# Bias of the experts as one stacked fp32r product for each half of the batch, and a router with 16 columns

### What is the reference?

```python
mla_out = ao @ o_w + o_b
probs = softmax(mla_out @ router_w + router_b)
topw, topi = top_k(probs, 2)
topw = topw / (topw.sum(-1, keepdims=True) + 1e-08)
combine = sum(one_hot(topi, 8) * topw[..., None], axis=-2)
h1 = gelu(einsum('bsd,edf->ebsf', mla_out, w1) + b1)
h2 = einsum('ebsf,efd->ebsd', h1, w2) + b2[:, None, None, :]
moe_out = einsum('bse,ebsd->bsd', combine, h2)
return hs + 0.3 * moe_out
```

### What was edited?

Three parts and a new plan.

The bias. b2s becomes a tile of 96 partitions and 512 columns: three blocks of 32 partitions, in each 4 sequences times 8 experts, and a block diagonal by sequence, so that one product serves four sequences. Blocks 0 and 1 hold the high part of b2, block 2 the low part. Against them stand, in comb3, the high part of comb, its low part, and its high part again. GpSimd clears the raw tile (it lies in the storage of sc, which is free until the second cross attention), SyncE fills it by twelve DMAs of 8 partitions, VectorE splits it behind the first router. comb3 is made by two VectorE operations behind combine. The transpose is one of 96 rows instead of four of 8, the copy to combT has 96 partitions and 128 columns instead of 8 and 512, and the bias product is one of fp32r with 512 columns.

The router. rwo has two times 8 columns, high and low part, without zeros (woT2 has the folded weights in both sets of partitions), and multiplies ao2, in fp32r. VectorE adds the two groups of 8 columns. The router now waits for ao2_ok and not for the DMA.

The plan. Nearly all stages keep their neighbours, but most are shifted by a few places; the diff shows the first line of each table. There is one warm more (46 for 45), and two "hot".

```diff
-        rwo = sb("rwo", [P, E0])
+        rwo = sb("rwo", [P, 2, E0], FP32R)
+        woT2 = sb("woT2", [D, LANES, 2, GROUPS * KPH])
...
-        combT = sb("combT", [E0, NHALF, T])
+        NB = HALF * E0
+        comb3 = sb("comb3", [P, NHALF, 3, NB], FP32R)
+        combT = sb("combT", [3 * NB, NHALF, S], FP32R)
+        b2raw = sc[0][0:3 * NB, :, :].rearrange("p b c -> p (b c)")[:, 0:HALF * D]
...
-        b2s = sb("b2s", [E0, D])
+        b2s = sb("b2s", [3 * NB, HALF * D], FP32R)
...
-            z_sel:0 warm:1 z_msp warm:3 a_q:0 warm:1 a_k spare warm:2 a_v:0 warm:5 p1_ctx:0 warm:2 p1_stats:0 warm:1 a_q:1
...
+            a_v:0 warm:1 a_k warm:1 b2l warm:2 a_q:0 warm:1 a_q:1 warm:4 z_sel:0 warm:1 p1_parts:1 z_q:0 p1_stats:0 warm:1 spare
...
-            sp.dma_start(b2s[:, :], b2).then_inc(s["w2_in"], 16)
...
+            def load_b2():
+
+                sp.wait_ge(s["power_ok"], 2)
+                for r in range(0, 3 * NB, E0):
+                    b = r // E0 % HALF
+                    sp.dma_start(b2raw[r:r + E0, b * D:(b + 1) * D], b2).then_inc(s["w2_in"], 16)
...
             def constants():
+                pool.memset(b2raw[:, :], 0.0)
...
+                for a in range(2):
+                    act.activation(woT2[:, :, a, :].rearrange("p j (g v) -> p j g v", v=KPH),
+                                   ps[:, 0, 0:LAT].rearrange("p (g j v) -> p j g v", g=GROUPS, v=KPH), ACT.Copy)
...
-                act.activation(combT[:, h, :], ps[0:E0, (7, 4)[h], :], ACT.Copy).then_inc(s["cT_ok"], 1)
+                act.activation(combT[:, h, :], ps[0:3 * NB, (7, 4)[h], 0:S], ACT.Copy).then_inc(s["cT_ok"], 1)
...
-                dve.tensor_scalar(rwo[:, :], ps[:, 4, 0:E0], upper[:, 0:1], None, ALU.mult)
+                a = did(dve.tensor_copy(rwo[:, 0, :], ps[:, 4, 0:E0]))
+                after(a)
+                dve.tensor_tensor(out=rwo[:, 1, :], in0=ps[:, 4, 0:E0], in1=rwo[:, 0, :].bitcast(FP32), op=ALU.subtract)
...
-                    a = did(dve.tensor_tensor(out=pb[:, hs, :], in0=v, in1=bias[:, :].unsqueeze(1).to_broadcast([P, HALF, E0]), op=ALU.add))
+                    a = did(dve.tensor_tensor(out=pb[:, hs, :], in0=v[:, :, 0:E0], in1=bias[:, :].unsqueeze(1).to_broadcast([P, HALF, E0]), op=ALU.add))
+                    after(a)
+                    a = did(dve.tensor_tensor(out=pb[:, hs, :], in0=v[:, :, E0:2 * E0], in1=pb[:, hs, :], op=ALU.add))
...
+                if h == 0:
+                    dve.wait_ge(s["w2_in"], 16 * (1 + 3 * HALF))
+                    a = did(dve.tensor_copy(b2s[:, :], b2raw[:, :]))
+                    after(a)
+                    r = slice(2 * NB, 3 * NB)
+                    dve.tensor_tensor(out=b2s[r, :], in0=b2raw[r, :], in1=b2s[r, :].bitcast(FP32), op=ALU.subtract)
...
+                dve.wait_ge(s["comb_ok"], 2 * h + 1)
+                vals = comb[:, hs, :].rearrange("p b e -> p (b e)")
+                a = did(dve.tensor_copy(comb3[:, h, 0:3:2, :], vals.unsqueeze(1).to_broadcast([P, 2, NB])))
+                after(a)
+                dve.tensor_tensor(out=comb3[:, h, 1, :], in0=vals, in1=comb3[:, h, 0, :].bitcast(FP32), op=ALU.subtract).then_inc(s["comb_ok"], 1)
...
-                mm(ps[:, 4, 0:E0], woT[:, :, :, :].rearrange("p j a x -> p (j a x)"), rw[:, :])
+                mm(ps[:, 4, 0:E0], woT2[:, :, :, :].rearrange("p j a x -> p (j a x)"), rw[:, :])
...
-                pe.wait_ge(s["aod_in"], 16 * LANES * (h + 1))
+                pe.wait_ge(s["ao2_ok"], h + 1)
+                pe.wait_ge(s["rwo_ok"], 1)
                 pe.wait_ge(s["ln_ok"], BATCH if h else HALF + 1)
                 for n in range(HALF):
-                    last = mm(ps[:, 4, n * E0:(n + 1) * E0], aoT[:, h, n * S:(n + 1) * S], rwo[:, :])
+                    last = mm(ps[:, 4, n * 2 * E0:(n + 1) * 2 * E0], ao2[:, h, n * S:(n + 1) * S], rwo[:, :, :].rearrange("p a e -> p (a e)"))
...
-                for n in range(HALF):
-                    last = nc.tensor.transpose(ps[0:E0, (7, 4)[h], n * S:(n + 1) * S], comb[:, h * HALF + n, :], ident[:, :])
-                last.then_inc(s["cT_ps"], 1)
+                nc.tensor.transpose(ps[0:3 * NB, (7, 4)[h], 0:S], comb3[:, h, :, :].rearrange("p r c -> p (r c)").bitcast(FP32),
+                                    ident[:, :]).then_inc(s["cT_ps"], 1)
...
-                for n in range(HALF):
-                    last = mm(ps[:, 5, n * D:(n + 1) * D], combT[:, h, n * S:(n + 1) * S], b2s[:, :])
-                last.then_inc(s["b2_ps"], 1)
+                mm(ps[:, 5, :], combT[:, h, :], b2s[:, :]).then_inc(s["b2_ps"], 1)
```

More of the change, by code:

```diff
@@ L313, in build @@
-            av:0,3 s2:1,1 ctxw:0 s1:2,0 msp:1 s1:2,1 s1:2,2 s2:1,2 s1:2,3 fr un:0 av:1,0 a_q:3 s1:3,0 s1:3,1 av:1,1 av:1,2 mT:2
-            s1:3,2 s2:1,3 da:0 s1:3,3 den:0 s2:2,0 mrow:1 s1:4,0 s2:2,1 un:1 av:1,3 msp:2 norm:0 mrow:2 av:2,0 s2:2,2 ctxw:1
-            s1:4,1 s2:2,3 mT:3 den:1 s1:4,2 msp:3 un:2 av:2,1 av:2,2 av:2,3 mrow:3 norm:1 s2:3,0 s2:3,1 msp:4 msp:5 s1:4,3 mrow:4
-            den:2 s1:5,0 s2:3,2 s2:3,3 un:3 norm:2 s1:5,1 av:3,0 s1:5,2 mrow:5 av:3,1 av:3,2 av:3,3 s1:5,3 s1:6,0 norm:3 mT:4
@@ L317, in build @@
-            msp:6 s1:6,1 w1:0 den:3 s2:4,0 s2:4,1 s1:6,2 mT:5 av:4,0 s2:4,2 s2:4,3 s1:6,3 av:4,1 av:4,2 s2:5,0 s2:5,1 un:4 av:4,3
-            mT:6 dw:1 s2:5,2 s1:7,0 mrow:6 s1:7,1 ao2:0 av:5,0 msp:7 av:5,1 den:4 s2:5,3 s1:7,2 mrow:7 s1:7,3 s2:6,0 router:0
-            s2:6,1 un:5 av:5,2 av:5,3 s2:6,2 p4_ctx:0 w1:1 mT:7 av:6,0 norm:4 av:6,1 combine:0 s2:6,3 av:6,2 s2:7,0 s2:7,1 un:6
-            den:5 av:6,3 av:7,0 s2:7,2 s2:7,3 fb p4_ctx:1 den:6 av:7,1 av:7,2 un:7 av:7,3 cT:0 den:7 gelu:0,0 norm:5 x2_init:0
@@ L321, in build @@
-            norm:6 m1:0,0,0 gelu:0,1 m1:0,0,1 norm:7 b2:0 m1:0,1,0 m1:0,1,1 w1:2 gelu:0,2 acc:0,0 m1:0,2,0 m2:0,0 m2:0,1 m1:0,2,1
-            gelu:0,3 m1:0,3,0 m1:0,3,1 acc:0,1 router:1 acc:0,2 w1:3 combine:1 m1:0,4,0 gelu:0,4 m2:0,2 m2:0,3 m1:0,4,1 m1:0,5,0
-            m1:0,5,1 m1:0,6,0 acc:0,3 m1:0,6,1 m1:0,7,0 gelu:0,5 gelu:0,6 m1:0,7,1 m2:0,4 acc:0,4 cT:1 m2:0,5 w1:4 ao2:1 m2:0,6
-            acc:0,5 w1:5 w1:6 b2:1 gelu:0,7 m1:1,0,0 m1:1,0,1 w1:7 gelu:1,0 m2:0,7 gelu:1,1 m1:1,1,0 x2_init:1 m2:1,0 acc:0,6
@@ new lines, in build @@
+            p1_scores:0 z_den p1_T:1 p1_norm:2 warm:3 p1_soft:0 p1_ctx:2 warm:1 p1_scores:1 z_msp z_const p1_pT:0 warm:1 p1_av:0
+            p1_soft:1 warm:1 p1_T:2 p1_pT:1 z_wqk warm:1 p1_ln:0 warm:1 z_sel:1 warm:2 p1_norm1:0 warm:3 p1_av:1 z_q:1 warm:1
+            p1_T2:0 warm:1 setup z_v:0 p1_qk:0 warm:1 z_identb p1_ln:1 warm:2 oT p1_split:0 warm:2 p1_norm1:1 z_v:1 p1_scores:2
+            p1_v:0 a_v:1 warm:1 rows:0 rows:1 p1_T2:1 rows:2 p1_split:1 rows:3 p1_qk:1 s1:0,0 fold:0 s1:0,1 p1_soft:2 fold:1
@@ new lines, in build @@
+            p1_pT:2 s1:0,2 s1:0,3 p1_av:2 fold:2 mT:0 p1_v:1 p1_ln:2 s1:1,0 p1_norm1:2 fold:3 s1:1,1 msp:0 s2:0,0 s2:0,1 s1:1,2
+            p1_T2:2 z_v:2 hot:0,28 s2:0,2 s1:1,3 hot:0,31 p1_qk:2 av:0,0 av:0,1 mT:1 s2:0,3 p1_split:2 a_q:2 av:0,2 p1_v:2 s1:2,0
+            p1_parts:2 s1:2,1 av:0,3 un:0 s2:1,0 s1:2,2 s2:1,1 s1:2,3 s2:1,2 av:1,0 mrow:0 s1:3,0 fr a_q:3 s1:3,1 msp:1 av:1,1
+            s1:3,2 mT:2 norm:0 den:0 s2:1,3 s1:3,3 av:1,2 s2:2,0 av:1,3 s2:2,1 s2:2,2 s1:4,0 un:1 av:2,0 av:2,1 dw:0 mrow:1 da:0
@@ new lines, in build @@
+            ctxw:0 mT:3 msp:2 mrow:2 den:1 s1:4,1 msp:3 av:2,2 s2:2,3 s1:4,2 s2:3,0 s1:4,3 s2:3,1 s1:5,0 un:2 mrow:3 norm:1 s2:3,2
+            av:2,3 s1:5,1 msp:4 s2:3,3 s1:5,2 av:3,0 msp:5 mT:4 s1:5,3 den:2 un:3 s1:6,0 norm:2 av:3,1 av:3,2 av:3,3 s1:6,1 den:3
+            s2:4,0 norm:3 mrow:4 s1:6,2 s2:4,1 s1:6,3 mT:5 s2:4,2 msp:6 s1:7,0 s2:4,3 av:4,0 av:4,1 av:4,2 s2:5,0 s2:5,1 mrow:5
+            mT:6 un:4 s1:7,1 s1:7,2 av:4,3 av:5,0 ao2:0 s2:5,2 av:5,1 s1:7,3 ctxw:1 w1:0 mrow:6 den:4 s2:5,3 av:5,2 router:0
@@ new lines, in build @@
+            s2:6,0 msp:7 av:5,3 un:5 s2:6,1 av:6,0 s2:6,2 norm:4 p4_ctx:0 combine:0 p4_ctx:1 mT:7 mrow:7 s2:6,3 den:5 av:6,1
+            av:6,2 s2:7,0 s2:7,1 fb av:6,3 un:6 s2:7,2 av:7,0 s2:7,3 cT:0 den:6 av:7,1 norm:5 w1:1 x2_init:0 norm:6 w1:2 av:7,2
+            w1:3 w1:4 av:7,3 m1:0,0,0 w1:5 un:7 norm:7 acc:0,0 den:7 b2:0 m1:0,0,1 gelu:0,0 w1:6 gelu:0,1 m1:0,1,0 m1:0,1,1
+            m1:0,2,0 m2:0,0 acc:0,1 m1:0,2,1 w1:7 gelu:0,2 ao2:1 acc:0,2 m2:0,1 m2:0,2 m1:0,3,0 m1:0,3,1 gelu:0,3 gelu:0,4
@@ new lines, in build @@
+            router:1 acc:0,3 m1:0,4,0 combine:1 m1:0,4,1 m1:0,5,0 fw1 m2:0,3 m2:0,4 m1:0,5,1 m1:0,6,0 gelu:0,5 gelu:0,6 gelu:0,7
+            m1:0,6,1 m1:0,7,0 m1:0,7,1 m2:0,5 cT:1 dw:1 m2:0,6 b2:1 acc:0,4 gelu:1,0 m2:0,7 m1:1,0,0 m1:1,0,1 acc:0,5 m1:1,1,0
+            gelu:1,1 gelu:1,2 acc:0,6 x2_init:1 gelu:1,3 m1:1,1,1 m1:1,2,0 m2:1,0 m1:1,2,1 x2b:0 m1:1,3,0 acc:0,7 m1:1,3,1
+            m1:1,4,0 m1:1,4,1 p4_ln:0 gelu:1,4 m2:1,1 p4_norm:0 acc:1,0 m2:1,2 p4_T:0 m2:1,3 acc:1,1 gelu:1,5 m1:1,5,0 acc:1,2
@@ L929, in logits @@
                 n = hs.stop - hs.start
```

(3 more changed lines are left out.)

35 lines of the change are left out of this document (14 added, 21 removed).

### What does the profiler show before the change?

One profiled execution on the slowest core, in us unless ns is written; L12 is line 12 of the kernel. 1 busy time (PEld: TensorE's weight loads), 2 busy tenths in 40 slices (PEclk: granted clock), 3 DMA queues, 4 the chain that ended last, 5 costly groups with the idle time before them and its releaser, 6 DMA issues.

```text
span 156.7 us, 3840 instructions
## 1 busy us (share of the span) xinstructions
PE 145.9 (93%) x1255; PEld 115.9 (74%) x1255; DVE 109.9 (70%) x411; ACT 99.9 (64%) x218; POOL 50.5 (32%) x155
## 2 busy tenths in 40 slices
PE   7999995897999899999999999999999899998893
PEld 5676872564766647567998999799899789687682
DVE  4858899969887649844429666556867996755763
ACT  8886675385498687999389264866630046855380
POOL 7498900433245474499600000500011201300100
PEclk9999999999999999999999999999999999999999
DMA  3538700743557523000100000000000000000022
GB/s 112 148 58 275 223 2 0 151 122 72 111 133 180 131 50 56 19 6 0 36 0 4 0 0 0 0 4 0 2 4 0 2 0 0 4 0 0 2 67 67
DMA packets 11070, 8.00 MB, mean 51 GB/s; under 512 B 1867, under 2 KB 10155, under 8 KB 11051
## 3 DMA queue, kind: packets, MB, share of 16 engines
q1 hardware_dynamic: 11051, 7.76, 20.0%
HBM read 5.26 MB, written 1.70 MB: 44 GB/s over the span
## 4 chain that ended last, share of the span: by engine, by line
PE 68%; DVE 14%; ACT 9%; issue 4%; POOL 3%; POOLq 0%; ACTq 0%
PE ps L1105 63%; DVE nmax L888 4%; DVE qbd L882 2%; ACT qbd L604 2%; PE ps L1396 1%; PE ps L1423 1%; ACT L766 1%; ACT L588 1%; DVE stats L790 1%; POOL xn L552 1%; PE ps L1145 1%; DVE res L857 1%; POOL xn L550 1%; POOL xn L546 1%; ACT pr L636 1%
## 5 line engine op out<-in xcount | busy, mean ns | idle before, releaser
L1001 DVE SCALAR_TENSOR_TENSOR vpad<-ps,comb,vpad 128x128 f32<-128x128 f32 x64 | 18.3, 343 | 11.7 <-PE ps L1105 11.7
L888 DVE TENSOR_REDUCE nmax<-ps 128x4 f32<-128x512 f32 x32 | 20.7, 684 | 5.2 <-PE ps L1105 5.0
L576 POOL TENSOR_TENSOR rstd<-veps,power 128x2 f32<-128x2 f32 (+1 forms) x6 | 4.8, 806 | 49.2 <-DVE veps L800 49.2
L667 ACT ACTIVATE pexp<-ps 128x512 f32<-128x512 f32 x32 | 18.1, 593 | 3.5 <-PE ps L1105 3.4
L1105 PE MATMUL ps<-w2s,qbd 128*128 128x128 f32 x128 | 16.2, 278 | 0.5 <-DVE vpad L1001 0.5
L1105 PEld LDWEIGHTS ps<-w2s,qbd 128*128 128x128 f32 x128 | 15.3, 192 | 1.3 <-issue 1.1
L1105 PEld LDWEIGHTS ps<-w2s,vpad 128*128 128x128 f32 x128 | 14.9, 192 | 0.5 <-ACT vpad L717 0.2
L1105 PE MATMUL ps<-w2s,vpad 128*128 128x128 f32 x128 | 15.1, 276 | 0.0
L717 ACT ACTIVATE qbd<-ps,b1o 128x512 f32<-128x512 f32 x16 | 9.9, 694 | 6.5 <-PE ps L1105 6.5
L1105 PE MATMUL ps<-kst,qbd 128*128 128x128 bf16 x128 | 11.2, 219 | 2.6 <-DVE nmax L888 2.6
L1105 PE MATMUL ps<-ao,w_lo 128*128 128x512 f32 x32 | 13.6, 424 | 0.0
(11 more groups left out here) (236 smaller groups left out, 344.6 us busy)
## 6 DMA issues: line engine op xcount, KB each, us to landing
w1s<-in_L_ffn_w_dram SPq DMA_DIRECT2D x1, 1024.0 KB, 5.4
kst<-scratch_k SPq DMA_DIRECT2D x8, 72.0 KB
qbd<-scratch_q SPq DMA_DIRECT2D x8, 72.0 KB
...
```

Of the source, the lines that this page charges most:

```text
L576: pool.tensor_tensor(out=rstd[:, i, seqs(u)], in0=veps[:, i, seqs(u)], in1=power[:, seqs(u)], op=ALU.pow).then_inc(s[f"ln{i}_rstd"], 1)
L667: act.activation(pexp[:, n % 3, :], ps[:, 2 + n % 2, :], ACT.Exp, scale=KPH ** -0.5).then_inc(s["p_ok"], 1)
L888: dve.tensor_reduce(nmax[:, b, g, :], ps[:, n % 2, :].rearrange("p (j t) -> p j t", t=S), axis=AX.X, op=ALU.max, negate=True).then_inc(s[" ...
L1001: dve.scalar_tensor_tensor(out=x2[:, a + i, :], in0=ps[:, 2 + k % 2, i * D:(i + 1) * D], scalar=comb[:, a + i, e:e + 1], in1=x2[:, a + i, ...
```

### What were the times without the change?

| | us |
|---|---|
| median of 3 runs | 160.58 |
| lowest and highest run | 159.92 and 161.89 |
| the profiled execution | 158.49 |
| its span, first to last instruction | 156.7 |
| TensorE busy | 145.9 |
| weight loads of TensorE busy (beside it) | 115.9 |
| VectorE busy | 109.9 |
| ScalarE busy | 99.9 |
| GpSimd busy | 50.5 |

### What did the forecast say?

TensorE bounds the expert stage, level with ScalarE at the first w2 product. First half 0.1, VectorE's wait -0.1 and second half 1.3 sum to 1.3 us gained: span 156.7 to 155.4, median 160.58 to 159.3 us, range 157.0 to 161.4.

### What happened to the run time?

Faster: a run takes 1.5% less time than it did.

The changed kernel takes 157.18 us, the median of 4 runs (156.54 to 158.21); the kernel before took 160.25 us beside it (4 runs, 159.75 to 161.89). The ratio is 0.985, 95% interval 0.9805 to 0.9896: faster, by less than 2%. Ratios here compare executions near the fastest of their kernel and leave out slow ones, so they are not the quotients of the medians (0.981 here). The forecast was 159.3 us with a range of 157.0 to 161.4. The profiled execution took 157.15 us with a span of 155.4, where the forecast had 157.2 and 155.4. That the spans agree to a tenth is partly luck, as the experiments show: three steps of the sum were off and cancelled.

The account below looks back on a forecast made before the run.

Parts of the forecast that it names:

- The frame: TensorE work counts fully in the expert stage; ahead of the first w2 product TensorE and ScalarE are level.
- The products' savings: TensorE per half: router 0.41, transposes 0.35, bias product 0.86, together 1.62 us; both halves 3.24 us.
- den comes at +0.2: The last sequence's den product on TensorE, first half: starts 0.2 us later than before.
- The front term (+0.2): Stages before the first scores: changed ScalarE fills cost 0.2 us net, bounds -0.5 and +0.8.
- the return: TensorE's waits for maxima ahead of den: 0.6 us taken back, against +0.6 of added work.
- second half 1.3: From the first w2 product on: 1.62 us saved less 0.3 for three more w2 groups; 1.3 gained, 0.5 to 1.6.
- tail 0: The tail keeps its order but for small exchanges: 0 us, between -0.5 and +0.5.
- first half 0.1 gained: Up to the first w2 product: den +0.2, then -0.3; 0.1 us gained, between -1.2 and +1.0.
- (a): Rival, both halves: full saving because early stages get faster; gain 2.9 us, 157.7, or 156.7 with the front; chance 0.22.
- (b): Rival, first half: VectorE late with comb, holding TensorE's transpose; decides from 1.3 us, 161.8 with 2.5 us; chance 0.10.
- (c): Rival, front: fills cost 0.8 more than taken, nothing returned at the maxima; +1.0, 160.3 us; chance 0.12.
- (d): Rival, new products: fp32r with 16 or 512 columns takes several passes; 160.4 us; chance 0.03.

Follow-up runs that it names:

- e2: Products of the kernel before on the changed kernel's order of work; 159.23 us, ratio 1.0000 to the kernel before.
- e5: Changed kernel with three more copies of the stacked bias product in the second half alone; 158.11 us, ratio 0.9893 to the kernel before.
- e8: Changed kernel with the new router only, bias products and transposes as before; 159.29 us, ratio 0.9962 to the kernel before.
- e4: Changed kernel with three more copies of the stacked bias product in the first half alone; 157.35 us, ratio 0.9877 to the kernel before.
- f1: Changed kernel run again without an edit; 157.38 us, ratio 0.9876 to the kernel before.
- e3: Changed kernel with the last sequence's 1/denominator as one VectorE reciprocal, replacing ScalarE's Ln and Exp; 155.38 us, ratio 0.9753 to the kernel before.
- e6: Changed kernel with VectorE's split of b2s made twice; 159.77 us, ratio 0.9985 to the kernel before.
- e1: New products on the order of work of the kernel before; 164.79 us, ratio 1.0188 to the kernel before.

### Why was the prediction right, and where it was not?

**The frame held.** TensorE's share is priced by the stretch. Work removed in the second half counts in full (e2, e5, e8). Work removed behind den 7 in the first half counts for nothing, since ScalarE's Ln, Exp, table load and first GELU release the product ahead of the first w2 product. The forecast gave 3.65 us from that den to the w2 product; it was 3.74, and 3.71 to 3.73 in e2, e4 to e8 and f1, with very different TensorE work. TensorE and ScalarE were level in the kernel before, as the forecast said: its second GELU, 0.68 us long by its own row and not the mean of 0.605 that I used, ended 0.11 us ahead of the w2 product, and the same 0.10 to 0.11 stand there in after and e3. The forecast idle time of 1.1 us was 1.18. e3 shows the cause: without Ln and Exp the distance from den 7 to the w2 product is 2.53.

**The products' savings were each a little too large.** Router 0.34 in the first half (forecast 0.41), transposes 0.32 (0.35), bias product 0.78 (0.86). The start behind another kind of product costs more than the 0.23 that I took; my upper price of 0.34 was the nearer one (0.31).

**Step "den comes at +0.2": wrong.** It was +0.72: 0.28 from the front and 0.44 behind the fold. The front term (+0.2) was about right. TensorE's two waits for maxima, 0.65 at 39.18 and 0.43 at 52.76, are gone in after, but two for exponentials, 0.29 at 43.56 and 0.34 at 63.36, are new; so the return was right in sum only. Missing was the wait for the stacks, 0.41 in the profiled execution and 0 in f1; the sum had no term for the moment at which TensorE comes for them. The rest of the distance is unchanged (47.75 after, 47.72 before, without the wait), so the work that the products save here (0.34 and 0.32) went into the order's own additions, as forecast in sum (e2: 48.27 without the wait).

**Step "second half 1.3": too low.** It was 1.58 (forecast at most 1.6). I took off 0.3 for three more w2 groups at 0.11. e2 has those groups and takes 37.20 us against 37.21: they cost nothing.

**Step "tail 0": too low by 0.2**, a gift of the order (e2).

**Step "first half 0.1 gained":** 0.52 lost. With +0.3 and +0.2 from the last two steps the sum came out the same. So the mechanism was right, and the span's exact agreement is not evidence for each of the terms.

**The level.** The median of 157.18 lies only 0.2 us above the lower end of the range, 2.1 under the forecast. No product explains this. The shown median of before, 160.58 of three runs, was 0.9 above that of the 57 later ones. The profiled span of before was 0.5 under the usual one, so that the usual gain in span is 1.75 us and not 1.3. And some 0.65 us came off outside the span, for which the sum had no term. That the range held is partly luck.

**The rivals.** (a), the full saving, did not happen: fold to den 7 is no shorter, and the 1.18 us stand idle. That the median lies at 157.18, below its 157.7, comes from the level, as said; the ratios of timed runs, 0.985 and 0.9876, say 2.0 to 2.4 us. By e2 the products alone explain 1.9 us in the rows. (b), VectorE late with comb, was near: level in after, 1.61 us of wait in e6, where 1.2 us of additional work, with what came on top, took the whole gain (I had it decide from 1.3 us on). In e1 a den waited 1.23 us behind the combine. (c): the front lost 0.28, not 1.0. (d): fp32r with 16 and with 512 columns has one record each.

**A version that beats both:** e3, measured twice. 155.38 us (0.9753) and 155.90 (0.9788), with profiled spans 1.1 and 0.9 us under the changed kernel's.
